# Group norm's reciprocal root on ScalarE in column tiles, and the attention result split on VectorE

### Which function is being tuned?

```python
x = out.transpose(0, 2, 1, 3).reshape(Bsz, L, NH, HD_V)
mu = x.mean(-1, keepdims=True)
var = ((x - mu) ** 2).mean(-1, keepdims=True)
normed = ((x - mu) / jnp.sqrt(var + EPS)).reshape(Bsz, L, VD)
gate = jax.nn.silu(hidden_states @ w_gated.T)
y = gate * normed @ w_proj.T
```

```python
tgt_update = jnp.einsum('bhts,bshd->bthd', attn, v).reshape(b, t, OUT_SIZE)
cat_tgt = jnp.concatenate([tgt, tgt_update], axis=2)
return jnp.einsum('btf,of->bto', cat_tgt, W_out) + b_out
```

### What was edited?

The squares are now summed by four products with one small matrix, one for each 128 rows of values, each into its own 32 rows of one bank (head variances scaled by 4, each head twice). ScalarE takes Ln with a bias of 4 EPS and then Exp with scale -1/2, once rounded to fp32r and once in full, into the free space of `vc`; VectorE forms in one operation the rounded value in some rows and the remainder in others; `sel8`, now 128 rows, spreads both. GpSimd's part, the turn over and its copy are gone. The attention result's high part is made by VectorE instead of ScalarE. ScalarE's copy of `riT` comes before Ln.

```diff
-R_ITEMS = (["dve"] * 4 + ["act"] + ["dve"] * 2 + ["act"] + ["dve"] * 8 + ["dve"] * 5 + ["act"] + ["dve"] * 2)
-(R_XT, R_QK, R_G, R_V, R_QT, R_KT, R_S, R_NK, R_O, R_VAR, R_GT, R_RB) = (
-    0, 1, (3, 18), (4, 7), 5, 6, (8, 9, 10, 11, 12, 13, 14, 15), 16, (17, 19), 20, 21, 22)
+R_ITEMS = (["dve"] * 4 + ["act"] + ["dve"] * 2 + ["act"] + ["dve"] * 8 + ["dve"] * 4 + ["act", None] + ["dve"] * 2)
+(R_XT, R_QK, R_G, R_V, R_QT, R_KT, R_S, R_NK, R_O, R_VAR, R_RB) = (
+    0, 1, (3, 18), (4, 7), 5, 6, (8, 9, 10, 11, 12, 13, 14, 15), 16, (17, 19), 20, 22)
...
-        sel8 = s1("sel8", [2 * NH, KV, P], f32r)
+        sel8 = s1("sel8", [P, KV, P], f32r)
...
-        sel64 = s1("sel64", [P, KV, NH])
+        selv = s1("selv", [P, P // KV])
+        lowrow = s1("lowrow", [P, 1])
+        eps4 = s1("eps4", [P, 1])
...
-        gr = riT
+        gr = s1("gr", [P, T], f32r)
+        rst, rst_hi = vc[:, 0, 0:T], vc[:, 1, 0:T].bitcast(f32r)
...
                 pe.wait_ge(*r_free(b, R_VAR))
-                for t in range(TPB):
-                    for g in range(KV):
-                        last = mm(rbank(R_VAR)[:, t * NH:(t + 1) * NH], sq[:, g, t * P:(t + 1) * P], sel64[:, g, :],
-                                  g == 0, g == KV - 1)
+                c = P // KV
+                for g in range(KV):
+                    last = mm(rbank(R_VAR)[c * g:c * (g + 1), 0:T], selv[:], sq[:, g, :], True, True)
                 filled("r", last)
 
-            def r_gt(b):
-                pe.wait_ge(gr_s, 2 * (b + 1))
-                pe.wait_ge(*r_free(b, R_GT))
-                for t in range(TPB):
-                    last = nc.tensor.transpose(rbank(R_GT)[0:2 * NH, t * P:(t + 1) * P],
-                                               gr_parts[:, t].rearrange("p a h -> p (a h)").bitcast(f32), ident[:])
-                filled("r", last)
-
             def r_rb(b):
-                pe.wait_ge(*r_read(b, R_GT))
+                pe.wait_ge(gr_s, b + 1)
...
-                if r: r_gt(i)
                 if x: x_out(j, 0)
                 if r: r_rb(i)
                 if x: x_out(j, 1)
...
-            def r_var(b):
-
-                dve.wait_ge(r_filled, r_item(b, R_VAR))
-                V.tensor_scalar(gvt[:].rearrange("p t h -> p (t h)"), rbank(R_VAR)[:, 0:TPB * NH], EPS, 4.0,
-                                ALU.add, ALU.mult).then_inc(r_by_dve, 1)
-
             def r_y(b):
+                dve.wait_ge(rst_s, 2 * (b + 1))
+                V.scalar_tensor_tensor(gr[:], rst_hi.bitcast(f32), lowrow[:, 0:1], rst, ALU.mult, ALU.add
+                                       ).then_inc(gr_s, 1)
...
                 V.tensor_tensor(flat_u, xbank(X_RB), u_raw[:].rearrange("p g t -> p (g t)"), ALU.mult
                                 ).then_inc(x_by_dve, 1)
+                dve.wait_ge(*x_read(b, X_RB))
+                V.tensor_copy(uT[:, 0].rearrange("p g t -> p (g t)"), flat_u).then_inc(uT_hi, 1)
                 dve.wait_ge(uT_hi, b + 1)
                 V.tensor_tensor(uT[:, 1].rearrange("p g t -> p (g t)"), flat_u,
...
-                if r: r_var(i)
                 if more: r_norm1b(i + 1)
                 if x: x_u(j)
...
+            V.memset(eps4[:], 4 * EPS)
...
                 act.wait_ge(r_filled, r_item(b, R_V[t]))
+                if not isinstance(b, int) or b > 0:
+                    act.wait_ge(gr_s, b)
                 copy(vc[:, t, :], rbank(R_V[t]), "r")
...
-            def r_gt(b):
-                act.wait_ge(r_filled, r_item(b, R_GT))
-                copy(gr[:], rbank(R_GT)[0:2 * NH, 0:T], "r")
+            def r_ln(b):
+                act.wait_ge(r_filled, r_item(b, R_VAR))
+                A.activation(rst, rbank(R_VAR)[:, 0:T], ACT.Ln, bias=eps4[:, 0:1]).then_inc(r_by_act, 1)
+
+            def r_exp(b):
+                act.wait_ge(*r_read(b, R_VAR))
+                A.activation(rst_hi, rst, ACT.Exp, scale=-0.5).then_inc(rst_s, 1)
+                act.wait_ge(rst_s, 2 * b + 1)
+                A.activation(rst, rst, ACT.Exp, scale=-0.5).then_inc(rst_s, 1)
...
-            def x_u(b):
+            def x_rs(b):
                 act.wait_ge(x_filled, x_item(b, X_RS))
                 copy(riT[:], xbank(X_RS)[0:2 * NH, 0:T], "x")
+
+            def x_u(b):
                 act.wait_ge(x_filled, x_item(b, X_U))
                 copy(flat(u_raw[:]), xbank(X_U), "x")
-                act.wait_ge(*x_read(b, X_RB))
-                A.activation(flat(uT[:, 0]), flat(u_f[:]), ACT.Copy).then_inc(uT_hi, 1)
...
                 if last: high_weights(4, 6)
+                if x: x_rs(j)
+                if r: r_ln(i)
                 if x: x_u(j)
+                if r: r_exp(i)
                 if r: x_v(i, 0)
                 elif x: act.drain().then_inc(x_by_act, 1)
                 if r: high_k(i)
-                if r: r_gt(i)
 
             act.sem_inc(r_by_act, r_all["act"])
...
-            def groups(b):
-                pool.wait_ge(*r_read(b, R_VAR))
-                G.tensor_tensor(grt[:].rearrange("p t h -> p (t h)"), gvt[:].rearrange("p t h -> p (t h)"),
-                                mhalf[:], ALU.pow).then_inc(grt_s, 1)
-                pool.wait_ge(grt_s, b + 1)
-                hold(pool)
-                G.tensor_copy(gr_parts[:, :, 0, :], grt[:]).then_inc(gr_s, 1)
-                pool.wait_ge(gr_s, 2 * b + 1)
-                G.tensor_tensor(gr_parts[:, :, 1, :], grt[:], gr_parts[:, :, 0, :].bitcast(f32), ALU.subtract
-                                ).then_inc(gr_s, 1)
...
                 if not isinstance(i, int) or i < B - 1: root(i + 1, 0)
-                if r: groups(i)
                 if z: scatter(i - 2)
...
-    v = np.arange(512).reshape(KV, P)
-    head = v // DV
-    sel64 = (head[:, :, None] == np.arange(NH)).astype(f).transpose(1, 0, 2) / f(DV)
-    sel8 = (head[None] == np.arange(NH)[:, None, None]).astype(f)
+    at = np.arange(P)
+    selv = (at[:, None] // DV == np.arange(P // KV)[None, :] % 2).astype(f) * f(4.0 / DV)
+    selv[:, 4:] = 0
+    sel8 = ((at[:, None, None] // (P // KV) == np.arange(KV)[None, :, None])
+            & (at[:, None, None] % (P // KV) < 4)
+            & (at[:, None, None] % 2 == (at // DV)[None, None, :])).astype(f)
+    lowrow = -((at % (P // KV)) // 2 == 1).astype(f)[:, None]
```

More of the change, by code:

```diff
@@ L41 @@
 FT += -FT % 4
-CONSTS = 17
+CONSTS = 18
 EARLY = 5
@@ L66, in build @@
 def build(nc, x, ctxT, maskrow, maskcol, wqkT, wvT, wgT, wpT, decay, wsT, bsk, bsv, wtT, bt, woT, bo,
-          rw1, rb1, rw2, rb2, ew1, eb1, ew2, eb2, rot_c, rot_s, delta, ident_in, sel64_in, sel8_in,
-          selh_in, iota_in, iota_t_in, before_in, base_in, pad_in, ids_in, parity_in, out):
+          rw1, rb1, rw2, rb2, ew1, eb1, ew2, eb2, rot_c, rot_s, delta, ident_in, selv_in, sel8_in,
+          selh_in, iota_in, iota_t_in, before_in, base_in, pad_in, ids_in, parity_in, lowrow_in, out):
     f32, bf16, u32 = mybir.dt.float32, mybir.dt.bfloat16, mybir.dt.uint32
@@ L192, in build @@
         rstd = s1("rstd", [P, 3, TPB])
-        mhalf = s1("mhalf", [P, TPB * NH])
+        mhalf = s1("mhalf", [P, TPB])
         before_f = R[:, 5, 0:P]
         w_v = R[:, 0:3, :].rearrange("p h s -> p (h s)")[:, 0:KD * 512].rearrange("p (k v) -> p k v", k=KD)
-        gvt = s1("gvt", [P, TPB, NH])
-        grt = s1("grt", [P, TPB, NH])
-        gr_parts = s1("gr_parts", [P, TPB, 2, NH], f32r)
         ri_parts = s1("ri_parts", [P, TPB, 2, NH], f32r)
@@ L227, in build @@
         qk_raw, g_raw, vc_raw = (pT_flat[:, n * KD * 512:(n + 1) * KD * 512] for n in range(3))
-        sel8_raw = pT_flat[0:2 * NH, 3 * KD * 512:3 * KD * 512 + KV * P]
+        sel8_raw = pT_flat[:, 3 * KD * 512:3 * KD * 512 + KV * P]
         selh_raw = pT_flat[0:2 * NH, 3 * KD * 512 + KV * P:3 * KD * 512 + (KV + KD) * P]
@@ L275, in build @@
         gr_s = sem("gr_s")
-        grt_s = sem("grt_s")
+        rst_s = sem("rst_s")
         rinv_s = sem("rinv_s")
@@ L439, in _ @@
             load("decay", delta_sb, delta)
-            consts = [(sel64[:], sel64_in), (sel8_raw.rearrange("p (g v) -> p g v", g=KV), sel8_in), (before_f, before_in),
+            consts = [(selv[:], selv_in), (sel8_raw.rearrange("p (g v) -> p g v", g=KV), sel8_in), (before_f, before_in),
                       (selh_raw.rearrange("p (g v) -> p g v", g=KD), selh_in), (iota8[:], iota_in), (base[:], base_in), (mcol[:], maskcol),
@@ L443, in _ @@
                       (bo_all[:], bo.partition_broadcast(P)), (b_r2[:], rb2.partition_broadcast(P)), (pad[:], pad_in), (ids[:], ids_in),
-                      (iota_t[:], iota_t_in), (parity[:], parity_in)]
+                      (iota_t[:], iota_t_in), (parity[:], parity_in), (lowrow[:], lowrow_in)]
             assert len(consts) == CONSTS
@@ L872, in _ @@
             pe.drain().then_inc(x_filled, 1)
-            r_gt(0)
             pe.wait_ge(sel_s, 2)
@@ L1332, in _ @@
             r_z(0, 1)
-            r_var(0)
             r_norm1b(1)
@@ L1635, in _ @@
             act.wait_ge(ld["const"], CONSTS * 16)
+            r_ln(0)
```

(6 more changed lines are left out.)

### Where does the old version spend its time?

How to read it: one execution, slowest core, us unless ns; L and a number is a source line. 1 busy time by engine, 2 the same in 40 slices (tenths; PEclk the granted TensorE clock), 3 DMA queues, 4 the chain that set the end, 5 groups by cost and what they waited for, 6 DMA issues and landing times.

```text
span 1189.7 us, 28896 instructions
## 1 busy us (share of the span) xinstructions
PE 1043.2 (88%) x8640; PEld 894.8 (75%) x8641; DVE 786.1 (66%) x2131; ACT 530.9 (45%) x1368; POOL 415.8 (35%) x370
## 2 busy tenths in 40 slices
PE   4589989999999999989999899997529999999994
PEld 3578868778777787878778787786418999999993
DVE  6566867768687687876878678785784444444441
ACT  3134625435364452644535345364704444444442
POOL 2123252432524425244251442413232443444333
PEclk9799999999999999999999999998759999999997
DMA  5110110101011010110101101017223444444442
GB/s 189 58 32 1 41 41 20 55 18 40 27 31 58 18 40 26 32 58 18 40 18 40 58 18 40 18 32 271 67 69 59 68 70 67 71 68 70 67 71 27
DMA packets 45998, 62.71 MB, mean 53 GB/s; under 512 B 7792, under 2 KB 38528, under 8 KB 45840
## 3 DMA queue, kind: packets, MB, share of 16 engines
q1 hardware_dynamic: 31376, 43.78, 11.7%
q0 software_dynamic: 14016, 18.01, 9.4%
q10 hardware_dynamic: 576, 0.53, 0.1%
HBM read 38.78 MB, written 23.48 MB: 52 GB/s over the span
## 4 chain that ended last, share of the span: by engine, by line
PE 51%; DVE 20%; POOL 11%; issue 10%; ACT 3%; DMA 3%; DVEq 1%; SPq 0%; POOLq 0%; ACTq 0%
PE psum L537 46%; POOL slot_in L1764 4%; POOL grt L1729 3%; DVE R L1033 3%; PE psum L911 2%; DVE xn L985 2%; DVE pT L1106 2%; DMA out<-yo,yi 2%; PE psum L892 1%; PE psum L554 1%; DVE xn L1080 1%; POOL rstd L1720 1%; DVE stats L976 1%; POOL k2T L1749 1%; DVE xb L1060 1%
## 5 line engine op out<-in xcount | busy, mean ns | idle before, releaser
L1812 POOL DMA_INDIRECT out<-yo,yi x72 | 111.8, 1553 | 186.2 <-DMA out<-yo,yi 150.8
L1526 ACT ACTIVATE pr<-psum,nmx 128x256 f32<-128x256 f32 x256 | 118.1, 488 | 48.2 <-DVE nmx L1094 48.2
L537 PE MATMUL psum<-w,hT 128*128 x864 | 120.0, 288 | 0.2
L537 PE MATMUL psum<-w,xT 128*128 x432 | 119.5, 412 | 0.4 <-DVE xT L1404 0.4
L537 PEld LDWEIGHTS psum<-w,hT 128*128 128x128 f32 x864 | 106.8, 189 | 0.7 <-issue 0.7
L1409 DVE TENSOR_TENSOR hT<-psum,hT 128x512 fp32r<-128x512 f32 x72 | 49.8, 692 | 76.7 <-ACT hT L1676 76.7
L1741 POOL TENSOR_TENSOR ctx_l<-ctx_raw,ctx_h 128x1024 fp32r<-128x1024 f32 x16 | 38.0, 2375 | 160.4 <-ACT ctx_h L1512 160.4
L1729 POOL TENSOR_TENSOR grt<-gvt,mhalf 128x16 f32<-128x16 f32 x16 | 46.7, 2917 | 117.1 <-DVE gvt L1046 117.1
L537 PEld LDWEIGHTS psum<-w,xT 128*128 128x128 f32 x432 | 76.7, 191 | 14.2 <-issue 0.8
L1764 POOL DMA_INDIRECT slot_in<-xn,posu x64 | 64.1, 1002 | 64.5 <-DVE posu L1210 39.9
L1094 DVE TENSOR_REDUCE nmx<-psum 128x2 f32<-128x512 f32 x128 | 79.5, 685 | 8.9 <-PE psum L537 7.6
(11 more groups left out here) (211 smaller groups left out, 2703.4 us busy)
## 6 DMA issues: line engine op xcount, KB each, us to landing
xt<-slot_in SPq DMA_DIRECT2D x72, 130.0 KB, 2.0
ctx_raw<-in_ctxT SPq DMA_DIRECT2D x16, 512.0 KB, 3.4
w<-in_ew SPq DMA_DIRECT2D x16, 512.0 KB, 7.5
xa<-in_x SPq DMA_DIRECT2D x16, 256.0 KB, 3.7
out<-xc SPq DMA_DIRECT2D x16, 256.0 KB, 2.2
mrow<-in_maskrow SPq DMA_DIRECT2D x16, 128.0 KB, 3.6
out<-yo,yi POOLq DMA_INDIRECT x72
pr<-in_wsT SPq DMA_DIRECT2D x1, 1024.0 KB, 9.1
```

The costliest lines, as they stand in the source:

```text
L537: return nc.tensor.matmul(o, l, r, start=first, stop=last)
L1526: ins = A.activation(pr[:, h, :], xbank(n)[:, g * T:(g + 1) * T], ACT.Exp, bias=nmx[:, t, h:h + 1], accum_out=rsum[:, t, h:h + 1])
L1812: G.indirect_dma_start(out[:, :], bass.IndirectOffsetOnAxis(ap=yi[:, k:k + 1], axis=0), yo[:, k, :], None, compute_op=ALU.add).then_inc(ad ...
```

### How long did it take before?

| | before |
|---|---|
| time, median of 3 runs | 1195.15 us (1192.07 to 1197.03) |
| profiled execution, its own time | 1191.51 us |
| span of its profile | 1189.7 us |
| PE busy | 1043.2 us (88%) |
| DVE busy | 786.1 us (66%) |
| ACT busy | 530.9 us (45%) |
| POOL busy | 415.8 us (35%) |
| mean granted TensorE clock | 0.959 |
| chain of waits: PE / DVE / POOL / ACT | 51% / 20% / 11% / 3% |

### What happened to the run time?

Faster: a run takes 3.0% less time than it did.

The changed kernel takes 1158.63 us (median of 4 runs, 1156.61 to 1161.52), beside 1194.99 us for the kernel before: a ratio of 0.9699, 95% interval 0.9668 to 0.9731.

What follows compares the result with a forecast made beforehand. TensorE, busiest at 88% of the span, was held at the seam by GpSimd's root. Gains of 1.0 and about 0.4 us, taken as 1.2 us a turn over fifteen turns, gave 18 us: 1177 us, range 1165 to 1198.

Steps and rivals of the forecast that it cites:

- The seam as the place: Between two turns: TensorE, busiest engine at 88% of the span, waits there, and GpSimd's later work is held up too.
- the wait of 1.31 us for the root's parts: At the seam: TensorE stands 1.31 us until the split of GpSimd's 2.90 us group norm root is there; the change removes it.
- the 0.38 us for turning them over: At the seam: TensorE spends 0.38 us turning the split root over; the change removes it.
- two table loads a turn of 1.28 us each: On ScalarE: assumed added loads, one before Ln and one before the Exps, 1.28 us each.
- fifteen turns as a multiplier: Middle of the kernel: 1.2 us a turn over fifteen turns, 18 us.
- The way to the other side: ScalarE: table loads cost twice their bar, copy 1.5 and combine 3 us later, about 1215 us; chance of slower 0.15.
- TensorE gives back 0.7 of the 1.7 us: At the seam: TensorE loses 0.7 us of the 1.7 us freed and gains 1.0 us a turn.
- a low half that was to end near 406.4: Attention result's split at the seam: low half ends near 406.4 instead of 406.18, with the split on VectorE.
- the group norm's combined factor: At the seam: new combine ends near 407.3, about when the output product's first half ends, after Exps ending near 406.7.
- the cheaper variance products: On TensorE: worth nothing, as TensorE waits for VectorE right after them.
- The 0.4 us for the root behind the low keys: GpSimd at the seam: third layer norm's root no longer queues behind low keys, adding about 0.4 us a turn.
- 1.2 us: Whole turn: gain taken as 1.2 us, from 1.0 us on TensorE and about 0.4 us for the root.

### Why was the prediction right about the side and wrong about the size?

The forecast was 1177 us, 18 us less than before; measured were 1158.63 against 1194.99 us (ratio 0.9699, interval 0.9668 to 0.9731), 36 us less. A turn below is one round of the first stage's loop. The values' product is the turn's product with `pT` and `v`, the output product the one with `w_o`, the spreading product the one with `sel8`, and x_y the one with `w_p`, which needs the gate. The seam is the stretch from the values' product to the next turn's first product. The low half is the rest that stays of the attention result once its rounded high part is taken off.

**The main cause.** GpSimd no longer takes the group norm's root at the seam between two turns. The root held up two things at once: TensorE, which waited 1.31 us for its parts and spent 0.38 us on turning them over, and GpSimd's own later work, behind which the third layer norm's root, and so the next turn's first product, stood. The change freed both, and the seam went from 14.61 to 12.49 us, the turn from 50.05 to 47.80 us. Twelve such turns make 27.0 us of the 31.6 us between the two profiled spans; 4.3 us more come from the third turn alone (52.11 to 47.79 us), in which GpSimd's first scatter came 1.7 us late before, and its third layer norm's root 1.8 us late with it; now they come 0.1 us late and not at all. What shows it: with the changed kernel as it is, and GpSimd merely doing its three old instructions (power, copy, difference) for nobody, the kernel took 1197.14 us, the seam 14.40 us and a turn 50.77 us (50.00 us where TensorE's clock stayed full), although TensorE's own wait stayed away. With the kernel before and only the 2.90 us power made a 0.22 us product, it took 1172.11 us, and 1.57 of the 2.25 us a turn were there.

**What held.** The seam as the place, the wait of 1.31 us for the root's parts and the 0.38 us for turning them over, two table loads a turn of 1.28 us each, and fifteen turns as a multiplier (the third gained twice the usual, the first two little). The way to the other side, table loads that cost twice their bar and make the kernel slower, did not come: Ln starts 0.02 us after its load's bar ends, and with the loads left out a turn took 47.73 instead of 47.80 us.

**The step that failed: "TensorE gives back 0.7 of the 1.7 us".** The 1.7 us are the wait and the turning over that the change takes from TensorE. The 0.7 us came from a low half that was to end near 406.4, delayed by 0.2 us by the first table load ahead of ScalarE's copy of the attention result and by 0.2 us by the split on VectorE, and from the group norm's combined factor, which was to be there near 407.3, after the second load and the two Exps. TensorE gave back next to nothing. The rows of before from which this is counted:

```profile
401.34 1.97 PE L537 MATMUL psum<-pT,v 128*32 128x256 f32 x32
401.37 0.37 ACT L1462 ACTIVATE riT<-psum 16x256 fp32r<-16x256 f32 x1 [1.91 <-PE psum L727]
...
404.83 0.63 ACT L1545 ACTIVATE uT<-r1th 128x512 fp32r<-128x512 f32 x1 [0.85 <-DVE r1th L1129]
```

From the values' product at 401.34 the forecast times are 5.1 and 6.0 us. In the changed kernel's trace the low half ends 4.64 us and the factor 5.34 us after that product, 0.06 and 0.18 us before TensorE takes them. Neither delay was there.

- The copy came exactly as late after the values' product as before: 2.05 us in both traces. Before, ScalarE's preceding copy (`riT`) started 0.03 us after that product; now it starts 1.10 us ahead of it, as the variance products, which stand ahead of it on TensorE, take 0.64 us instead of 1.93 us. So the first load ran before anybody wanted ScalarE, and the second started right after the copy, 0.2 us sooner than was reckoned; the Exps after it took 0.42 us each instead of 0.49. The forecast had called the cheaper variance products worth nothing because TensorE waits for VectorE right after them; they hardly move the values' product (35.42 and 35.31 us after the turn's start), but they let ScalarE start early. This is read from the rows; no run changed the variance products alone.
- VectorE's cast takes 0.43 us where ScalarE's took 0.63 us. The hops between engines are no part of it: in both kernels the cast starts 0.04 us after VectorE's product, and the low half 0.02 to 0.03 us after the cast. The low half starts 3.95 us after the values' product instead of 4.16 us: 0.2 us sooner, not later. With this split alone in the kernel before, a turn took 49.87 instead of 50.05 us (1190.66 us, ratio 0.997, interval 0.9949 to 0.9991).

As a result the output product starts 1.61 us sooner, and x_y 1.79 us sooner: the whole of the 1.7 us, where the forecast had TensorE 1.0 us ahead.

**The sum.** The forecast added 1.0 and 0.4 us and then wrote 1.2 us, a cut for which it gave no row. The 0.4 us for the root behind the low keys was about right: from x_y on, the seam is 0.33 us shorter (4.89 to 4.56). 1.79 and 0.33 us are the seam's 2.12 us. The remaining 0.13 us of a turn lie in its first 5 us, at TensorE's transposition of a layer norm's output, which starts 4.86 instead of 4.99 us after the turn's first product; the wait before it is 0.42 instead of 0.53 us. What ended that wait sooner stays open. With 2.25 us a turn over fifteen turns the forecast's own sum would have been 34 us.

**How the terms hang together.** The forecast treated GpSimd's queue as a small extra. It is the condition for the rest: with GpSimd's old work put back, TensorE's 1.8 us are worth 0.2 us in the seam, and of the turn nothing is left. In most turns the 2.19 us that TensorE then stands are followed by the lower clock as well, which costs 0.7 to 1.0 us. The split on VectorE is likewise a condition, not a gain: put back on ScalarE in the changed kernel, it cost 1.47 us a turn (1178.53 us), because the second table load and the Exps then stood behind it and TensorE waited 1.07 us for the factors.

The medians differ by 36.4 us and the two profiled spans by 31.6 us; the turns account for the latter. The remaining 5 us are the choice of executions: the profiled one of before took 1191.51 us, 3.5 us under its median, and that of the changed kernel 1160.17 us, 1.5 us over its own.

### What carries over to other kernels?

When an engine off the critical path is relieved, follow its whole queue and not only the one consumer that visibly waits: here, besides TensorE's visible wait, the third layer norm's root started 0.5 us after its statistics were ready, and taking away TensorE's wait alone gave nothing. When work moves to an engine, look also at when that engine becomes free, which can change with an edit elsewhere that seems worth nothing; a delay of 0.2 us that is put on such a chain by estimate needs both ends read from the rows. Before a low-priority task is moved behind an urgent one, see what will then run beside it.

### What was not expected of the hardware?

- A two-instruction normalization on VectorE took 1.60 us instead of 0.74 us while GpSimd subtracted beside it (low keys, 1.26 us); the first of the two took 1.28 us instead of 0.4.
- After a stand of TensorE of 2.19 us, with a few short transposes around it, the granted clock was 0.65 and 0.60 in the next two windows, and 12 products took 4.61 us instead of 3.01 us. After the same stand in three other turns of that run the clock stayed at 1.00 and they took 3.00 to 3.03 us, as after shorter stands, 0.61 us in the kernel before and 0.27 us in the changed one (3.02 and 3.01 us).
- Changing ScalarE's table costs its bar of 1.28 us and no more in these traces, and two in every turn cost 0.07 us a turn in the middle of the kernel. In the first turn, with no other stage's work to cover them, both stand in the chain that ends last, 2.57 us.
